# Routing stage: four unread TensorE products added to each of its sixteen rounds

### Which function is being tuned?

```python
h = _L0_tok_ref(x, L0_tok_W, L0_tok_b)                # wavelet maps -> 64 tokens
h = jnp.concatenate([h, txt], axis=1)                 # (128, 96, 64)
h = h + _L0_attn_ref(_layernorm(h, axis=-1), ...)     # causal convolution by 64 taps
h = h + _L0_ffn_ref(_layernorm(h, axis=-1), ...)      # mixture of 8 experts, best two of each token
h = h + _L1_attn_ref(_layernorm(h, axis=-1), ...)     # attention, 8 heads, sigmoid
h = h + _L1_ffn_ref(_layernorm(h, axis=-1), ...)      # best one of 8 experts

# inside _L0_ffn_ref, for tokens of width 64:
logits = tokens @ router_w.T
probs = softmax(logits)
rw, re = top_k(probs, 2)
rw = rw / rw.sum(-1, keepdims=True)                   # weights of the two chosen experts
out = tokens + sum over e of combine[:, e] * (gelu(tokens @ w1[e] + b1[e]) @ w2[e] + b2[e])
```

### Which lines change?

In each of the 16 rounds, after the deduction and the router products of the round before, TensorE computes four products of 128 x 128 by 128 x 512 from the expert weights `up_high`, as in the eight at the end of the stage. They go to a logit bank that is not in use at that time and nobody reads them. There is no new wait.

```diff
@@ route, TensorE's program @@
                     last.then_inc(scored, 1)
 
+                def keep_warm(n, to):
+                    for _ in range(n):
+                        nc.tensor.matmul(to[:, :], P["up_high"][:, 0:128], P["up_high"][:, :], start=True,
+                                         stop=True, skip_group_check=True)
+
                 pe.wait_ge(loaded, 16 * WEIGHT_LOADS)
@@
                     if t >= 1:
                         deduct(t - 1)
                         score(t - 1)
+                    if t < NRG:
+                        keep_warm(4, ps_logit[NQ - 1 if t < NRG - PER else 0])
                     if t == 8:
                         pe.wait_ge(up_split, 1)
```

### What did one profiled run look like?

One profiled execution on the slowest core, in us unless ns is written; L12 is line 12 of the kernel. 1 busy time (PEld: TensorE's weight loads), 2 busy tenths in 40 slices (PEclk: granted clock), 3 DMA queues, 4 the chain that ended last, 5 costly groups with the idle time before them and its releaser, 6 DMA issues. The chain is left out here.

```text
span 828.1 us, 20436 instructions
## 1 busy us (share of the span) xinstructions
PE 760.4 (92%) x5984; PEld 608.2 (73%) x5984; DVE 619.1 (75%) x1518; ACT 495.5 (60%) x1163; POOL 279.3 (34%) x411
## 2 busy tenths in 40 slices
PE   6989655789999997999999999999979999999995
PEld 3668555677888874666666666666659999999995
DVE  1786888397888864478877878777738888888885
ACT  4872444356766754667777776777645555565552
POOL 3442664202222243355242434333111232232222
PEclk9999755599999999899999999999989999999998
DMA  9930244313222223021211111111000111111111
GB/s 183 199 41 2 48 100 100 85 35 70 62 57 53 57 63 82 29 54 40 54 43 52 43 47 48 44 51 30 23 19 21 30 29 38 29 29 29 38 29 30
DMA packets 105128, 43.74 MB, mean 53 GB/s; under 512 B 92376, under 2 KB 104236, under 8 KB 105085
## 3 DMA queue, kind: packets, MB, share of 16 engines
q1 hardware_dynamic: 104484, 43.11, 23.1%
q10 hardware_dynamic: 312, 0.08, 0.1%
q0 software_dynamic: 288, 0.02, 0.0%
HBM read 23.51 MB, written 13.37 MB: 45 GB/s over the span
## 5 line engine op out<-in xcount | busy, mean ns | idle before, releaser
L1433 ACT ACTIVATE attn<-at_scores 96x768 f32<-96x768 f32 x128 | 99.6, 803 | 31.1 <-PE at_scores L1347 28.7
L1479 DVE TENSOR_TENSOR xm_low<-at_xm,xm_high 128x384 fp32r<-128x384 f32 x128 | 65.4, 552 | 64.1 <-ACT xm_high L1426 64.1
L105 POOL TENSOR_TENSOR ln_variance<-ln_power,norm_consts 96x4 f32<-96x4 f32 x64 | 12.5, 196 | 275.3 <-DVE ln_power L99 275.3
L1356 PE MATMUL at_ax<-attn,x_tokens 96*64 96x384 f32 x512 | 95.5, 493 | 0.3 <-ACT halves_out L1461 0.3
L1161 DVE TENSOR_TENSOR gated<-hidden,ex_gate 128x384 f32<-128x384 f32 x128 | 68.4, 549 | 19.8 <-PE ex_gate L1031 15.8
L1702 PE MATMUL la_y<-down_low,hidden_high 128*128 128x256 f32 (+1 forms) x384 | 82.2, 295 | 0.0
L1122 ACT ACTIVATE hidden<-ex_up,up_bias 128x384 f32<-128x384 f32 x128 | 69.7, 580 | 14.7 <-PE ex_up L1023 11.8
L1702 PE MATMUL la_y<-down_high,hidden_high 128*128 128x256 f32 (+1 forms) x384 | 77.7, 283 | 0.5 <-DVE chosen_output L1843 0.5
L1702 PE MATMUL la_y<-down_high,hidden_low 128*128 128x256 f32 (+1 forms) x384 | 77.3, 283 | 0.0
L1843 DVE TENSOR_REDUCE chosen_output<-la_y 128x64 f32<-128x512 f32 x96 | 66.2, 689 | 8.3 <-PE la_y L1721 2.1
L1484 DVE COPY attn_x<-at_ax 128x384 f32<-128x384 f32 x128 | 67.8, 551 | 5.2 <-PE at_ax L1356 2.7
(11 more groups left out here) (214 smaller groups left out, 1988.0 us busy)
## 6 DMA issues: line engine op xcount, KB each, us to landing
image<-in_x SPq DMA_DIRECT2D x8, 441.0 KB
xs<-ln_high SPq DMA_DIRECT2D x32, 96.0 KB, 2.3
xs<-ln_low SPq DMA_DIRECT2D x32, 96.0 KB, 2.3
xn_dram<-ln_out SPq DMA_DIRECT2D x32, 96.0 KB, 1.7
xt_dram<-halves_out SPq DMA_DIRECT2D x64, 48.0 KB, 2.0
wq_raw<-xt_dram SPq DMA_DIRECT2D x32, 96.0 KB, 2.5
wk_raw<-xt_dram SPq DMA_DIRECT2D x32, 96.0 KB, 2.4
x_tokens<-xn_dram SPq DMA_DIRECT2D x32, 96.0 KB, 1.9
```

Of the source, the lines that this page charges most:

```text
L1356: last = nc.tensor.matmul(ps_x[BANK_OF[b]][side(s), 0:CH * T], xt[q][:, b * D:(b + 1) * D], attn[b][:, s * CH * T:(s + 1) * CH * T], start ...
L1433: nc.scalar.activation(attn[b][:, :].rearrange("p (s n) -> p s n", s=2), ps_s[b % 2][0:T, :].rearrange("p (s n) -> p s n", s=2)[:, :, 0:CH ...
L1479: nc.vector.tensor_tensor(ml[q][:, at], ps_m[:, bank(s)], mh[q][:, at].bitcast(F32), ALU.subtract).then_inc(xm_low, 1)
```

### How fast was the old version?

| what | before |
|---|---|
| median of 3 runs | 831.5 us |
| the profiled execution, its own time | 829.96 us |
| span in the profile | 828.1 us |
| TensorE's products busy | 760.4 us, 92% |
| VectorE busy | 619.1 us, 75% |
| ScalarE busy | 495.5 us, 60% |
| GpSimd busy | 279.3 us, 34% |
| mean granted TensorE clock, whole span | 0.941 |

### Did it help?

New time over old: 1.0083, so slower.

The change made the kernel slower. It takes 838.01 us, the median of five runs (836.32 to 838.99), against 830.63 us of the kernel before, five runs too: a ratio of 1.0083, with a 95% interval from 1.0064 to 1.0103. The forecast was 831.0 us and no change. One of the ten executions of the kernel with added products in the last two rounds, further down, took 941.43 us at a mean granted clock of 0.742, where the others had 0.94 to 0.95, and its median leaves that one out.

A forecast was written before the change was run, and what follows sets the result against it. VectorE was taken to pace the routing stage. Savings of 1.0 and 0.45 us, about -1.5, less about 1 us given back if the clock falls before the experts' stage, net about -0.5: 831.0 us, range 828.8 to 834.5.

The forecast's parts named there:

- VectorE sets the pace, so added work falls into TensorE's idle time: Routing stage: four products cost about 1.9 us a round, some 30 us over sixteen, nearly filling TensorE's 26.0 us of waits.
- VectorE waited once for TensorE, 1.0 us for the router's logits: Routing stage: VectorE's only wait for TensorE, 1.0 us for the router's logits, was expected to vanish.
- The fuller engine is granted full clock for most of the stage: Routing stage: busier TensorE gets full clock except in the longest waits, halving its other products; little reaches the end.
- The forecast for a full clock: Routing stage: -1.0 us from the logits wait and -0.45 us from the store queue, about -1.5 us before any give-back.
- 0.45 from the store queue: End of routing stage: 0.90 us transposes ahead of the store queue, at full clock, make it about 0.45 us earlier.
- The store queue ends the stage, so TensorE's end does not matter: End of routing stage: TensorE's closing products end at 158.24 us, the sync queue issues until 159.26, then the next stage begins.
- the prediction's unlikely case: Clock stays at half in the routing stage: closing products end some 2.7 us after the queue; about 838 us.
- The other side that was named: Routing stage at half clock: three choices each up to 1.5 us later, about 838 us; slower by over 0.3%: 0.24.

### Why was the prediction wrong?

**The main cause.** The four added products of a round stand on TensorE ahead of products that VectorE needs next, and most ran at half clock, at about 1.85 us a round. VectorE needs two things from TensorE in this stage: the router's logits, at the start of the first choice of experts, and the chosen gates, which TensorE transposes ("turns") and ScalarE copies. With only 20 of the 64 left, in the rounds just ahead of the first logits and of the first two turned gates, the kernel still took 835.70 us, 5.3 us more than before (interval 3.5 to 8.0 us), and VectorE's two waits for turned gates rose to 5.5 us each. With the same number in five rounds behind which TensorE had been idle it took 829.32 us, a ratio of 0.999, at the same granted clock of 0.50.

**VectorE sets the pace, so added work falls into TensorE's idle time: right for some rounds, wrong for those that count.** VectorE is the busiest engine of the stage, 9.48 of 10 us in one stretch, and TensorE waited 26.0 us for it in all. But that sum hides who waits in which round. In the two rounds that precede the first turned gates TensorE was back to back even before the change, from 117.03 to 122.17 us, and VectorE waited 1.97 us for it.

**VectorE waited once for TensorE, 1.0 us for the router's logits: this count was the first step that failed.** It took only the wait whose releaser was named as TensorE. Two more, 3.9 us together, were named as waits for ScalarE's copy of the gates, and that copy waits for TensorE's transposes of them. After the change those two came to 8.0 us, the first logits to 2.9, and a new wait for squares, which ScalarE makes for the layer norm, to 1.6. TensorE's products begin and end in program order, as the Trainium skill, "TensorE: Matmul & The Clock Gate", section "The mechanism", says; this trace agrees: the transposes of the gates start at 147.11 us, behind fillers that start at 145.25 and take 2.05 us.

**The fuller engine is granted full clock for most of the stage: the second step that failed, and the one that decided.** The granted clock was 0.61 and 0.84 in the two stretches from 110 to 130 us and 0.50 from there to 170. TensorE's products followed each other without a recorded wait from 134.89 to 147.63 us and stayed at half clock. Where the clock had risen, at the first turned gates, VectorE's wait was 2.30 us; where it had not, at the second, it was 5.68. When the clock was kept at 1.00 by 86 more unread products in TensorE's waits, the kernel took 827.89 us, a ratio of 0.9974 (0.9959 to 0.9988), and the stage was 1.6 us shorter than before. The forecast for a full clock had been 1.5 us, but by other pieces: 1.0 from the logits and 0.45 from the store queue. In the run VectorE's last scaling came 1.9 us sooner after the stage's start, 0.8 of it from the turned gates, and from there to the next stage it took 0.3 us longer. So the nearness of this sum is partly luck, and the clock that it assumed was not granted.

**The store queue ends the stage, so TensorE's end does not matter: held at full clock, not at half.** In the kernel after, TensorE's closing products ended at 169.83 us, the queue at 168.70, and the next stage followed TensorE. From VectorE's last scaling to that stage it took 2.3 us longer; the prediction's unlikely case had 2.7. With fillers in the last two rounds alone the stage was 2.0 us longer, but the kernel's time, 831.33 us, has a ratio of 1.0012 (0.999 to 1.0034), so the share of this part in the time stays open. At full clock the queue did end the stage, at 160.07 us against 155.94 for TensorE.

**The other side that was named** was the clock staying at half, each of three choices up to 1.5 us later, and about 838 us. The kernel took 838.01. Its pieces differed: the waits at which the three choices start grew by 1.9, 0.3 and 3.7 us, and of the 10.1 us that the stage lost some 2.5 came back later in the kernel. So the agreement of the total is partly luck. Its chance of 24% was too low, because the rise of the clock was inferred from a busier engine and from nothing in the trace that showed such a mix of products raising it.

**Slower work on VectorE is not needed for it.** Its own operations took the same time: its busy time in the whole span was 619.1 us before and 619.6 after.

### What carries over to other kernels?

Before work is put on an engine "that waits anyway", follow each wait of the pacing engine back through the engines between: a wait named after a copy may be a wait for the engine that is about to get slower. Place the added work by rounds; at half clock the same twenty products cost nothing in five rounds and 5.3 us in five others. Here products that were to raise the clock paid only in the run in which they closed TensorE's waits from the start of the stage; judge such products at the clock that was granted, not at the one that they are for.

### What was not expected of the hardware?

TensorE was busy without a wait for 12.7 us (134.89 to 147.63 us) at a granted clock of 0.50, while in the experts' stage of the same run it was 0.99 and 1.00 from 170 to 190 us. Fuller occupation did bring the clock up at other times in this run, but it did not last. The clock was 0.50 from 92.30 to 107 us, all without a wait, then 0.98 from 110 to 112.2 us, and 0.50 again behind a wait of 2.03 us; it was 0.96 from 122 to 126.4 us, and 0.50 again behind a wait of 3.68 us. In the run with the clock at 1.00 the longest wait of TensorE from 92 to 152 us was 0.82 us, and when it then sat idle for 4.58 us before the experts' stage, the clock was 0.50 in the next 5 us. So it was probably the absence of longer waits that held the clock; no run tells this apart from the larger number of products. In the kernel before it had fallen around a wait of 3.02 us at 89 to 92 us and stayed at 0.50 until the experts' stage. The Trainium skill, "TensorE: Matmul & The Clock Gate", section "Why this matters for your kernels", advises to leave no long idle gaps between bursts of products, so that the clock is not lost in mid-kernel; the falls here, behind waits of 2.03 to 4.58 us, agree.
